# A two-layer attention and expert kernel: four expert places of half width, and pieces of work moved between stages

## What was changed

Of the 39 places of the second layer's experts, 35 keep 256 rows and the last 4 are given 128: the second product, the GELU, the low parts of the hidden values, the bias and the scatter of such a place are done for 128 rows. The first product of a short place still has 256 columns (the new argument `width` is used by no caller). The table puts the remainder of an expert, where it is at most 128 rows, into a short place while there are any.

The other parts: the rows of the first tile are turned in attention step 15 and half of its first product is issued in step 16, where the turn stood before; the statistics of the input rows of batches 1 to 3 are computed batch by batch between attention steps 1 to 6, where before batches 2 and 3 stood together in front of step 2 and GpSimd raised 24 columns to a power at once; the normalisation of a pair of row tiles is cut in two functions, which for the last pair stand apart, and the first top-two choice is moved ahead of a shared output; the table is computed in three parts between shared steps, its end rows first. The order of some loads on the sync engine and the order of some ScalarE work follow.

```diff
@@ -58,6 +58,8 @@
 HG = G1 // 2
 GS = T // R
 G2 = (2 * T + E * (R - 1)) // R
+GH = 4
+GF = G2 - GH
 REGION = T + R
 NO_ROWS = E * REGION
 S2 = NO_ROWS + R
...
@@ -454,8 +469,10 @@
                     x_load(2, 0, rows(xs1, slots_of(2, 0, 0)))
                     w1_load(1, 1, "W1a")
                     w2_load(1, 1, "W2a")
+                if s >= NP_:
+                    copy_step(s, s % 2)
+            x_load(3, 1, rows(xs1, slots_of(3, 1, 0)))
             w1_load(2, 2, "W1a")
-            x_load(3, 1, rows(xs1, slots_of(3, 1, 0)))
             w2_load(2, 2, "W2a")
             with sp.Fori(2, E - 1) as n:
                 moe1_loads(n, 0, n + 1, ("W1a", "W2a"))
...
@@ -527,7 +544,7 @@
                         sp.wait_ge(x2_kept[b], 16)
                 shared_step(t, t % 2)
                 if t == 10:
-                    sp.wait_ge(rt_done, 6)
+                    sp.wait_ge(ends_known, 1)
                     for e in range(E):
                         no_rows(sp.value_load(end_row[0:1, e:e + 1], min_val=e * REGION, max_val=e * REGION + T))
 
...
@@ -553,6 +570,7 @@
                 sp.dma_start(b2b[par][:], io["b2"][ds(e, 1), :].broadcast_to([P, D])).then_inc(b2_in[par], 16)
 
             shared_x(GS - 1, 1)
+            sp.wait_ge(rt_done, 6)
             routed_w1(0, 0)
             routed_w2(0, 0)
             shared_step(GS - 4, 0)
...
@@ -736,7 +754,8 @@
                     gate_turn(s - 3)
                 folds(s, 0)
                 if s == NP_:
-                    x_turn(0, 0)
+                    pe.wait_ge(score_ready, 2 * NP_)
+                    first_product(0, 0, 0, 0, (0, 1))
                 if Bs:
                     attend(0)
                 if A:
@@ -747,11 +766,11 @@
                     scores(1, 1)
                 if s >= 3:
                     gate(s - 3)
+                if s == NP_ - 1:
+                    x_turn(0, 0)
                 folds(s, 1)
                 if Bs:
                     attend(1)
-            for s in range(NP_ + 1):
-                att_step(s)
 
             def product(dst, lhs, rhs, chunks):
 
...
@@ -786,7 +805,7 @@
                     last = product(bank[5 + par][:, u * D:(u + 1) * D],
                                    lambda c, part: (h_h, h_l)[part][par][:, c, u * P:(u + 1) * P],
                                    lambda c, part: (w_h, w_l)[part][wb][:, 2 + c // 4, (c % 4) * D:(c % 4 + 1) * D], FC)
-                if 1 in rows:
+                if 1 in rows or of_half(g):
                     last.then_inc(y_ps, 1)
 
 
@@ -821,17 +840,20 @@
                         second_product(g - 1, (k - 1) % 2, n if k % 2 else None, (k - 1) % 4 // 2)
                     if x2_too and k % 2 == 0:
                         half_gate(p, k // 2)
-            first_product(0, 0, 0, 0, (0, 1))
+            for s in range(NP_ + 1):
+                att_step(s)
+            first_product(0, 0, 0, 0, (2, 3))
             gate_turn(NP_ - 2)
-            first_product(0, 0, 0, 0, (2, 3))
+            x_turn(1, 1)
+            pe.wait_ge(z_ready, NP_)
+            second_product(0, 0, 0, 0, (0,))
             gate(NP_ - 2)
-            x_turn(1, 1)
             gate_turn(NP_ - 1)
+            second_product(0, 0, 0, 0, (1,))
             first_product(1, 1, None, 0, (0, 1))
             gate(NP_ - 1)
             x_turn(2, 0)
             first_product(1, 1, None, 0, (2, 3))
-            second_product(0, 0, 0, 0)
             moe1_sets(0, False, (2,))
             pe.wait_ge(gate_ready, NP_)
             count_slots(3, choices(2), counts_in(bank[7], 2))
...
@@ -1022,7 +1044,8 @@
                     turned(s - 3)
                 folds(s, 0)
                 if s == NP_:
-                    x_high(0, 0)
+                    hidden_high(0, 0, 0)
+                    hidden_high(0, 0, 1)
                 if A:
                     exps(0)
                 if s >= 2:
...
+                if s == NP_ - 1:
+                    x_high(0, 0)
                 if A:
                     exps(1)
                 if 12 <= s < 16:
                     w_part(0, s - 12, 0)
-            for s in range(NP_ + 1):
-                att_step(s)
...
@@ -1114,19 +1138,20 @@
                 A_(AR[:, b * TPB:(b + 1) * TPB, 0:D], AR[:, b * TPB:(b + 1) * TPB, 0:D], ACT.Tanh).then_inc(c_tanh, 1)
 
             def hidden(g, par, bias):
-
+                n = P if of_half(g) else R
                 act.wait_ge(y_ps, g - 1)
                 for j in range(FC // 2 + 1):
                     if j < FC // 2:
                         act.wait_ge(h_ps, 4 * g + j + 1)
                         act.wait_ge(h_low, 4 * g - 3 + j)
                         for c in (2 * j, 2 * j + 1):
-                            last = A_(gel[:, j, (c % 2) * R:(c % 2 + 1) * R], bank[1 + j][:, (c % 2) * R:(c % 2 + 1) * R],
+                            last = A_(gel[:, j, (c % 2) * R:(c % 2) * R + n], bank[1 + j][:, (c % 2) * R:(c % 2) * R + n],
                                       ACT.Gelu, bias=bias[:, c:c + 1])
                         last.then_inc(gelu_done, 1)
                     if j:
                         act.wait_ge(gelu_done, 4 * (g - G1) + j)
-                        A_(pair_of(h_h, par, j - 1), gel[:, j - 1, :], ACT.Copy).then_inc(h_ready, 1)
+                        A_(h_h[par][:, 2 * j - 2:2 * j, 0:n], gel[:, j - 1, :].rearrange("p (c r) -> p c r", c=2)[:, :, 0:n],
+                           ACT.Copy).then_inc(h_ready, 1)
 
             def shared_step(t, par):
                 x_high(G1 + t + 1, 1 - par, "shared" if below(t, GS - 1) else "routed")
...
@@ -1416,10 +1454,11 @@
 
                 if C:
                     norm_start(s - 2)
-                if s == NP_:
-                    x_rest(0, 0)
                 if M:
                     sums(s - 1, 1)
+                if s == NP_:
+                    hidden_rest(0, 0, 0)
+                    hidden_rest(0, 0, 1)
                 if A:
                     mask_and_max(0)
                 if s in (7, 11):
...
@@ -1456,15 +1497,21 @@
             att_step(0)
             batch_stats(1)
             att_step(1)
-            batch_stats(2)
-            batch_stats(3)
-            row_stats(TPB, NT - TPB)
-            text_terms(others)
+            batch_terms(1)
             v.wait_ge(par_in, 16 * NPAR)
             att_step(2)
-            text_shift(2, others)
+            text_shift(2, of_batch(1))
+            batch_stats(2)
             att_step(3)
-            for s in range(4, NP_ + 1):
+            batch_terms(2)
+            att_step(4)
+            text_shift(3, of_batch(2))
+            batch_stats(3)
+            att_step(5)
+            batch_terms(3)
+            att_step(6)
+            text_shift(4, of_batch(3))
+            for s in range(7, NP_ + 1):
                 att_step(s)
 
 
...
@@ -1501,6 +1540,8 @@
                     last = ve.bn_stats(rows6[:, ds(2 * p + u, 1), :].rearrange("p o d -> p (o d)"), xh[par][:, u, :])
                 link(last)
                 row_stats(2 * p, 2)
+
+            def half_normed(p, par):
                 at = ds(2 * p, 2)
                 link(ve.tensor_scalar(ln[:, 4, at], ln[:, 3, at], EPS, None, ALU.add))
                 rsqrt(ln[:, 1, at], ln[:, 4, at], ln[:, 5, at])
...
                     e = n - (1 - k % 2) - E * half
                     moe1_out(g - 1, (k - 1) % 2, e)
             norm_start(NP_ - 1)
-            hidden_rest(0, 0, 0)
-            hidden_rest(0, 0, 1)
-            logits(NP_ - 2)
             hidden_rest(0, 0, 2)
             hidden_rest(0, 0, 3)
             x_rest(1, 1)
+            logits(NP_ - 2)
             w_rest(1, 0, 1)
             hidden_rest(1, 1, 0)
             logits(NP_ - 1)
...
@@ -1587,10 +1627,11 @@
                 rsqrt(r1[:, at], t_b[:, at], t_c[:, at])
 
             def gelu_rest(g, par):
+                n = P if of_half(g) else R
                 for j in range(FC // 2):
                     v.wait_ge(h_ready, 4 * g + j + 1)
-                    ve.tensor_tensor(pair_of(h_l, par, j), gel[:, j, :], pair_of(h_h, par, j).bitcast(F32),
-                                     ALU.subtract).then_inc(h_low, 1)
+                    ve.tensor_tensor(h_l[par][:, 2 * j:2 * j + 2, 0:n], gel[:, j, :].rearrange("p (c r) -> p c r", c=2)[:, :, 0:n],
+                                     h_h[par][:, 2 * j:2 * j + 2, 0:n].bitcast(F32), ALU.subtract).then_inc(h_low, 1)
 
             def shared_rest(t, par):
                 x_rest(G1 + t + 1, 1 - par, "shared" if below(t, GS - 1) else None)
...
@@ -1618,8 +1659,9 @@
             half_rows(HP - 1, 1)
             gelu_rest(G1, 0)
             moe1_out(G1 - 1, 1, E - 1)
+            half_normed(HP - 1, 1)
             shared_rest(1, 1)
-            shared_out_step(0, 0)
+
             def top_two(half):
 
                 at = slice(half * HT, (half + 1) * HT)
@@ -1681,10 +1723,11 @@
                 link(ve.tensor_tensor(POS[:, :, at], OH[:, :, at], by_expert(pair(w1, at), HT), ALU.mult))
```

(109 more changed lines are left out.)

47 lines of the change are left out of this document (23 added, 24 removed).

## The computation

```python
def _cross_attn(text, img, mask, ...):
    x = _ln(text, ln_gamma)
    q = x @ Wq; k, v = split(img @ Wkv)          # 8 heads of 64
    attn = softmax(where(mask, q k^T, -max))
    return _ln((attn @ v) @ Wo, out_gamma)
...
# layer 1
activated = tanh(attended) + text
raw = softmax(activated @ w_gate)                # best and second expert, each with cap = 256 places
hidden = relu(einsum('ebcd,edh->ebch', ein, w1)) # w1: 8 x 256 x 1024
eout = einsum('ebch,ehd->ebcd', hidden, w2)      # w2: 8 x 1024 x 256
x = x + tanh(moe_out + activated)
...
# layer 2, on _layernorm(x)
top_w, sel = top_k(softmax(x_flat @ gate_w.T), 2)
h = gelu(x_flat @ W1[e].T + b1[e])               # 256 -> 1024
y = h @ W2[e] + b2[e]                            # 1024 -> 256
out = sum of top_w * y over the two experts, + shared expert (sW1, sb1, sW2, sb2)
```

## Where the time went without the edit

| | |
|---|---|
| median of 3 runs | 1318.34 us (1317.42 to 1318.57) |
| profiled execution, its own time | 1315.5 us |
| its span in the trace | 1314.0 us |
| TensorE (PE) busy | 1277.4 us, 97% |
| TensorE weight load (PEld) busy | 1236.9 us, 94% |
| VectorE (DVE) busy | 917.9 us, 70% |
| ScalarE (ACT) busy | 814.2 us, 62% |
| GpSimd (POOL) busy | 565.1 us, 43% |
| mean granted TensorE clock | 0.993 |
| PE's share of the chain that ended last | 78% |

### One profiled run, no edit

The page is one execution under the profiler, slowest core; times in us unless marked ns, Lnnn a source line. Parts: engine busy times, 40 slices in busy tenths (PEclk is TensorE's granted clock), DMA queues, the critical chain, the costliest instruction groups (busy, mean ns, idle before and its releaser), DMA issues.

```text
span 1314.0 us, 28774 instructions
## 1 busy us (share of the span) xinstructions
PE 1277.4 (97%) x9936; PEld 1236.9 (94%) x9936; DVE 917.9 (70%) x1764; ACT 814.2 (62%) x1615; POOL 565.1 (43%) x475
## 2 busy tenths in 40 slices
PE   7899998999999999999999999999999999999996
PEld 5788777999999999999999999999999999999996
DVE  3667787585555567887687553578778877887784
ACT  6567666434434444444464645788888888888883
POOL 4433678247652343453427672033333333333334
PEclk9999999999999999999999999999999999999999
DMA  9243322466665665565735547477787778777874
GB/s 303 79 149 120 119 95 88 150 168 178 187 168 135 188 178 161 159 177 141 200 125 203 195 166 238 157 236 219 221 250 237 218 222 249 237 216 223 251 237 72
DMA packets 125059, 240.29 MB, mean 183 GB/s; under 512 B 18384, under 2 KB 99136, under 8 KB 110656
## 3 DMA queue, kind: packets, MB, share of 16 engines
q1 hardware_dynamic: 90912, 189.56, 42.7%
q0 software_dynamic: 31328, 45.50, 17.4%
q10 hardware_dynamic: 2752, 4.37, 1.0%
HBM read 170.03 MB, written 65.16 MB: 179 GB/s over the span
## 4 chain that ended last, share of the span: by engine, by line
PE 78%; POOL 8%; issue 7%; DVE 4%; DMA 2%; SPq 1%; ACT 1%; POOLq 0%; DVEq 0%; ACTq 0%
PE bank L760 71%; POOL area L1845 3%; POOL xs L1866 2%; PE bank L658 2%; POOL AR L1860 1%; PE bank L806 1%; POOL rstd L1852 1%; DMA wqT<-in_WqT 1%; PE bank L700 1%; POOL ln L1887 1%; DMA out_rows<-y 1%; PE bank L798 1%; PE bank L720 0%; PE bank L604 0%; PE bank L596 0%
## 5 line engine op out<-in xcount | busy, mean ns | idle before, releaser
L760 PE MATMUL bank<-x_h,w_h 128*128 128x256 f32 x1392 | 402.0, 289 | 4.1 <-DVE h_l L1592 3.4
L760 PE MATMUL bank<-w_h,h_h 128*128 128x256 f32 x1392 | 395.3, 284 | 0.0
L760 PE MATMUL bank<-x_h,w_l 128*128 128x256 f32 x1392 | 395.3, 284 | 0.0
L760 PE MATMUL bank<-x_l,w_h 128*128 128x256 f32 x1392 | 395.2, 284 | 0.0
L760 PE MATMUL bank<-w_l,h_h 128*128 128x256 f32 x1392 | 393.9, 283 | 0.0
L760 PE MATMUL bank<-w_h,h_l 128*128 128x256 f32 x1392 | 393.9, 283 | 0.0
L1359 DVE TENSOR_TENSOR w_l<-raw,w_h 128x1024 fp32r<-128x1024 f32 x224 | 274.4, 1280 | 16.8 <-ACT w_h L960 16.5
L760 PEld LDWEIGHTS bank<-x_h,w_h 128*128 128x128 f32 x1392 | 268.3, 193 | 4.7 <-issue 2.0
L760 PEld LDWEIGHTS bank<-x_l,w_h 128*128 128x128 f32 x1392 | 268.6, 193 | 0.0
L760 PEld LDWEIGHTS bank<-x_h,w_l 128*128 128x128 f32 x1392 | 268.3, 193 | 0.0
L760 PEld LDWEIGHTS bank<-w_l,h_h 128*128 128x128 f32 x1392 | 267.1, 192 | 0.0
(11 more groups left out here) (236 smaller groups left out, 1505.9 us busy)
## 6 DMA issues: line engine op xcount, KB each, us to landing
raw<-in_W1b SPq DMA_DIRECT2D x39, 1024.0 KB
raw<-in_W2b SPq DMA_DIRECT2D x39, 1024.0 KB, 5.2
xr<-xs SPq DMA_DIRECT2D x71, 256.0 KB, 4.3
raw<-in_W1a SPq DMA_DIRECT2D x16, 1024.0 KB
raw<-in_W2a SPq DMA_DIRECT2D x16, 1024.0 KB, 5.1
xs<-fill SPq DMA_DIRECT2D x12, 680.0 KB, 5.5
b2b<-in_b SPq DMA_DIRECT2D x39, 128.0 KB, 4.5
X<-in_x SPq DMA_DIRECT2D x4, 1024.0 KB, 11.5
```

Of the source, the lines that this page charges most:

```text
L760: last = mm(dst, lhs(c, p), rhs(c, q), start=(c == 0 and n == 0), stop=(c == chunks - 1 and n == 2))
```

## Expected

TensorE was taken to bound nearly the whole span; 11.5 + 3.5 + 4.5 + 3 = 22.5 us off 1318.3 us gave about 1296 us, expected between 1289 and 1304 us.

## On the chip

The kernel now needs 1.5% less time.

The changed kernel took 1297.99 us (median of 4 runs, 1295.69 to 1299.98) against 1317.88 us for the kernel before: a ratio of 0.9849 (95% interval 0.9831 to 0.9867), 1.5% or 19.9 us faster. Its profiled execution was the slowest of the four, 1299.98 us with a span of 1298.1 us, so its span is 15.9 us shorter, not 19.9.

A forecast was written before the change was run, and what follows sets the result against it.

The forecast's parts named there:

- four parts: Short places 11.5 us, statistics gap 3.5, gap behind attention 4.5, low hidden parts' wait and small table waits 3; sum 22.5.
- a quarter of a tile's matmuls: Routed stage: each short place drops 24 of 96 matmuls, 2.88 us, four times 11.5 us, all on the path.
- just fits: Short places: ScalarE has 9.0 us per place, against 9.9 us of work less perhaps 1.5 for shorter GELUs and copies.
- the tail gains nothing: Kernel end: gain about nothing; last scatter waits 3.83 us for the one before, only 2.9 us of matmuls behind that.
- the 24 products moved into the gap: Between attention and first tile, 3.7 us idle, then 10 us at 0.85 clock: moving them gives back about 4.5 us.
- a gap of 3.6 us and a clock of 0.79: At 58 to 66 us, TensorE idle beside GpSimd's 24-column power; 8 columns a time recover about 3.5 us.
- the way to a slower kernel: Short places give no gain and work in ten attention steps delays softmax 0.5 us or more each: about 1323 us; slower 0.04.
- these and the table together: The 3.4 us wait for low hidden parts behind the normalisation, and small waits near the table, shrink by about 3 us.

The follow-up runs named there:

- the kernel with the earlier split: Against the changed kernel, places 35 to 37 split the next place's first weights after the second hidden part, not the fourth; 1295.54 us, ratio 0.9828.

## Review

### Why the prediction was right in its total and wrong in the share of the short places

The forecast was 1296 us, between 1289 and 1304; the kernel took 1297.99 us, 19.9 us less than before (ratio 0.9849, 0.9831 to 0.9867), where 22.5 us had been summed from four parts.

**The main cause, shown by undoing it part by part.** TensorE bounds the kernel, and four things took work or idle time out of its line. With the first tile alone put back behind the attention the kernel took 1304.06 us (ratio 0.9908), 7.8 us more than the change; with all 39 places whole 1304.21 us (0.9907), 7.6 us more; with the normalisation and the first choice as before 1302.50 us (0.9884), 4.6 us more; with the statistics as before 1300.02 us (0.9870), 2.8 us more. Each difference carries about 3 us of uncertainty either way, and the changed kernel's own error is in all four, so their sum of 22.8 us doesn't contradict the 19.9 us. The table in three parts wasn't undone alone; the two traces show a lead of 1.3 us more in its stretch. By the medians the two largest causes are the 96 matmuls that the short places drop and the filled gap behind the attention; the uncertainty doesn't part them from the third, and 2.8 us for the statistics isn't parted from nothing.

**The short places: the matmuls went, a third of their time stayed.** The forecast took a quarter of a tile's matmuls, 11.52 / 4 = 2.88 us, four times, 11.5 us in all, and argued from ScalarE's busy time that its work "just fits" into the 9 us of a short place. The matmuls did go (9840 for 9936), but the places gave only 7.6 us. The step that failed compared an engine's busy time with the length of a place. In the short places neither ScalarE nor VectorE is full (22.5 and 25.2 us busy of the last 41 us before the tail); a chain through them is longer than a place: first product 5.8 us, last GELU and its copy, the next place's first high weight part 0.95 us, its two low parts 2.3 us, and only then the next first product, 10.7 us from one first product to the next (10.6 us in the changed kernel), where TensorE has 9.07 us of work. A whole place has 11.95 us, and with all places whole TensorE had no wait from 1240 to 1284 us. With a quarter of the weight bytes loaded for those places the kernel was no faster (1297.20 us, ratio 0.9852) and TensorE still waited 1.4 and 1.8 us in front of the first products; with the full loads and the weight parts moved ahead in the two engines' order the first products stood 9.07 us apart, with no wait in front of them, and the kernel took 1295.54 us (0.9828; the 2.8 us alone are within the uncertainty, the gone waits are what shows it). So the chain through the engines' order of work, and not the bytes of the weights, is the cause of those waits.

**The last place adds a wait of its own, and once the clock.** In the changed kernel's profiled execution the last second product waited 4.4 us for its weights, whose load landed 7.3 us after its issue, and 15 of its 24 matmuls then ran at the lower of TensorE's two clock levels (granted clock 0.50 at 1286.2 to 1289.4 us, 1.2 of 2.4 GHz). The first lines (start us, us, engine, line):

```profile
1281.52 0.28 PE L779 MATMUL bank<-w_h,h_l 128*128 128x256 f32 x1
1286.18 0.55 PE L779 MATMUL bank<-w_h,h_h 128*128 128x256 f32 x1 [4.38 <-issue]
...
1287.17 0.41 PE L779 MATMUL bank<-w_l,h_h 128*128 128x256 f32 x1
1287.38 0.41 PE L779 MATMUL bank<-w_h,h_l 128*128 128x256 f32 x1
```

The matmuls of the last two lines start 0.21 us apart where 0.12 us is the pace elsewhere, and the 24 matmuls took 4.6 us for 2.9. The Trainium skill, page "TensorE: Matmul & The Clock Gate", section "Wait — 56ns, not 53.3ns?", states that back-to-back matmuls start N divided by 1.2 GHz apart while the array is cold (N is the number of columns); by it an estimate for 256 columns is 213 ns. The trace agrees: the 14 steps from 1286.53 to 1289.52 us take 214 ns each.

That execution was the slowest of the four and its end isn't typical. Three of the kernels with a part undone have the same short places, and their last second product waited 1.8 to 2.0 us and then ran at full pace:

```profile
1285.72 0.36 PE L775 MATMUL bank<-w_h,h_h 128*128 128x256 f32 x1 [1.95 <-issue]
...
1288.91 0.36 PE L779 MATMUL bank<-w_h,h_h 128*128 128x256 f32 x1 [1.86 <-issue]
...
1287.98 0.36 PE L779 MATMUL bank<-w_h,h_h 128*128 128x256 f32 x1 [1.84 <-issue]
```

(the first with the first tile put back, the second with the normalisation put back, the third with the statistics put back). Their other waits are the changed kernel's: 1.1 to 1.3 us for rows and 1.84 us in front of the last first product. The first of them adds up to 11.5 us of matmuls removed, 4.9 us of waits and a tail 1.3 us shorter, a gain of 7.9 us, close to the 7.6 us that the medians give the short places.

In the changed kernel's profiled execution the sum is: 11.5 us of matmuls removed, 7.5 us of new waits (1.3 for rows, 1.8 and 4.4 for weights), 1.7 us for the clock, and a tail 2.8 us shorter: a gain of 5.1 us, where the traces show 4.5.

**The end was mis-sized too, the other way.** The forecast held that the tail gains nothing, as the last scatter waits 3.83 us for the one before. From the last matmul to the end of the span it went from 10.1 us (1303.86 to 1314.0) to 7.3 us (1290.78 to 1298.1). The scatter of the place before landed 2.2 us behind the last matmul in the kernel before and 1.0 us behind it in the changed one, where that matmul had itself been held up, so 1.1 us of this gain are the late product's wait in another guise. The other 1.7 us are the second scatter that a short place doesn't have: behind that landing the kernel before took 8.0 us and the changed one 6.3 us to the end, and with all places whole again it was 8.2 us. The forecast left this scatter out.

**The seam behind the attention: the way was right, the size isn't settled.** The forecast gave 4.5 us to the 24 products moved into the gap between attention and first tile, where TensorE idled 3.7 us and then ran at 0.85 of its clock. The traces before and after show 4.9 us, the trace with the first tile put back 2.1 us, its median 7.8 us. The idle time at 220 to 230 us went from 3.7 to 1.5 us, not to nothing, and the clock still fell for a while (0.90 and 0.93 in the two stretches of 10 us). The clock's price varies: with the first tile put back, the profiled execution had the same idle time and the full clock through the seam. It took 1299.5 us and the other four 1302.97 to 1305.16 us; one of these had the same mean clock, 0.997, so the clock isn't the whole of that difference, and the rest stays open.

**The statistics: oversized.** The forecast took 3.5 us from a gap of 3.6 us and a clock of 0.79 at 58 to 66 us. The gap was filled and the clock rose to 1.00, but VectorE now does the other batches' statistics in the next steps, and TensorE idles 2.5 us at 66 to 100 us, where it had no idle time. The lead at the end of the attention was 1.6 us; undone alone, it cost 0.8 us there in the trace and 2.8 us (within some 3 us) in the medians. That the batches' work would be given back in later steps stood in the forecast only as the way to a slower kernel, and it was true in part.

**The normalisation and the choice: undersized.** About 3 us were forecast for these and the table together; the traces show 3.7 and 1.3 us, and undoing the first cost 4.5 us in its trace and 4.6 us in the medians, and it brought a wait of 3.5 us for VectorE's choice of experts (2.2 us in the kernel before, none in the changed one) and of 1.9 us for low hidden parts (3.4 us before, 0.9 changed).

So the total came near partly by luck, because misses cancel: by the medians the short places gave about 4 us less than forecast and the statistics perhaps 1 to 2 us less, and the normalisation with the table, and perhaps the seam, more.

### What to carry to other kernels

When a stage's bounding engine gets less work per step, don't compare the other engines' busy shares with the new step; follow the chain from one of its instructions through the other engines back to the same instruction of the next step, and compare its length (here 10.7 us) with the step (9.1 us). Work that the next step needs, that doesn't depend on this step's last results and only stands behind them in an engine's program, is the first thing to move (here it took away the waits in front of the first products). A gap in front of a busy matrix engine can be worth more than its length, since the clock may fall behind it (0.85 for 10 us in one trace, not at all in another); and work spread out of a gap into the next steps is gained only as far as those steps have room.

### What the runs showed of the hardware

Behind a wait of 4.4 us, 15 of 24 matmuls ran some 0.21 us apart before they came back to 0.12 us. Behind the wait of 2.6 us in the kernel with the earlier split they stayed at 0.12 us to the last, and so they did behind waits of 1.8 to 2.0 us in three other kernels; but in the kernel with quarter loads, behind a wait of 1.84 us, the first nine were 0.12 us apart and the last 14 0.21 us, with a granted clock of 0.50. The length of the wait alone didn't decide. The same seam, with 3.7 us of idle time at 220 to 230 us in both, went with a clock of 0.98 and then 0.85 in the kernel before and of 1.00 and 1.00 in one execution of the kernel with the first tile put back. And the last weight load of the kernel, 1 MB, landed in 4.8 us in one execution (issued at 1273.40 us) and in 7.3 us in another (at 1275.27 us).
